# Packing the wait and the places of four steps into one word of a count matrix

**Profile.** The page is one execution under the profiler, slowest core; times in us unless marked ns, Lnnn a source line. Parts: engine busy times, 40 slices in busy tenths (PEclk is TensorE's granted clock), DMA queues, the critical chain, the costliest instruction groups (busy, mean ns, idle before and its releaser), DMA issues. The chain is left out here.

```text
span 4656.7 us, 75358 instructions
## 1 busy us (share of the span) xinstructions
PE 3951.4 (85%) x20467; PEld 3164.8 (68%) x20468; DVE 2394.6 (51%) x7328; ACT 1043.9 (22%) x3006; POOL 1820.3 (39%) x1831
## 2 busy tenths in 40 slices
PE   6567999999989878876999999794999998565579
PEld 4235888888879757653888888543777777455455
DVE  6794111114442365444565555577788886444444
ACT  3761000000015410000333333100222222122222
POOL 0000000000005357776545554364555662777740
PEclk8789999999989989998999999896999999767779
DMA  2433444445532254443223232373222231678730
GB/s 63 166 152 114 140 138 125 127 127 164 155 95 70 91 158 123 131 139 106 76 65 75 74 80 68 77 173 97 72 73 80 83 90 41 206 235 250 238 114 22
DMA packets 342674, 544.02 MB, mean 117 GB/s; under 512 B 73324, under 2 KB 221086, under 8 KB 342220
## 3 DMA queue, kind: packets, MB, share of 16 engines
q1 hardware_dynamic: 222456, 292.60, 21.0%
q0 software_dynamic: 87136, 223.97, 17.3%
q10 hardware_dynamic: 32884, 25.07, 1.8%
HBM read 415.53 MB, written 125.77 MB: 116 GB/s over the span
## 5 line engine op out<-in xcount | busy, mean ns | idle before, releaser
L1490 POOL DMA_INDIRECT rows<-table,src_c x784 | 747.2, 953 | 519.5 <-issue 232.7
L2261 POOL DMA_INDIRECT rows<-expert_rows,vectors_t x56 | 54.1, 966 | 1379.3 <-POOLq L70 1308.8
L1490 POOL DMA_INDIRECT rows<-attention_table,src_c x392 | 427.8, 1091 | 321.0 <-PE bank L1681 154.1
L3078 POOL DMA_INDIRECT rows<-table,src_c x392 | 370.6, 945 | 202.9 <-issue 111.5
L1681 PE MATMUL bank<-rows,sel 128*125 x1536 | 421.8, 389 | 26.8 <-SPq L1502 13.4
L3129 DVE TENSOR_TENSOR_SCAN weights_t<-scratch,weights_t,bank 128x512 f32<-128x512 bf16 x196 | 240.2, 1267 | 255.2 <-PE bank L3161 255.2
L1550 DVE TENSOR_TENSOR y<-bank,y 125x256 f32 (+1 forms) x366 | 155.5, 425 | 396.2 <-PE bank L1681 391.1
L3161 PE MATMUL bank<-ident,rows 128*128 128x128 f32 x784 | 159.4, 370 | 214.6 <-DMA rows<-table,src_c 212.4
L1681 PEld LDWEIGHTS bank<-rows,sel 128*125 128x125 f32 x1536 | 261.4, 193 | 54.2 <-issue 33.7
L3161 PEld LDWEIGHTS bank<-ident,rows 128*128 128x128 f32 x784 | 127.6, 192 | 242.6 <-DMA rows<-table,src_c 214.1
L1679 PEld LDWEIGHTS bank<-ident 128*125 128x125 f32 x920 | 157.6, 189 | 154.3 <-SPq L1507 135.7
(11 more groups left out here) (590 smaller groups left out, 8100.6 us busy)
## 6 DMA issues: line engine op xcount, KB each, us to landing
scanned<-weights_t SPq DMA_DIRECT2D x98, 512.0 KB, 3.8
sel<-edge_counts SPq DMA_DIRECT2D x141, 312.5 KB, 2.8
ht<-edge_counts SPq DMA_DIRECT2D x141, 312.5 KB, 2.8
edge_counts<-weights_t SPq DMA_DIRECT2D x25, 1562.5 KB, 5.7
scratch<-edge_counts SPq DMA_DIRECT2D x93, 312.5 KB, 2.8
scratch<-src_rows SPq DMA_DIRECT2D x98, 256.0 KB
rows<-table,src_c POOLq DMA_INDIRECT x1176, 3.3
scratch<-bars SPq DMA_DIRECT2D x98, 128.0 KB, 4.6
```

Source lines behind the costliest of these rows:

```text
L1490: pool.indirect_dma_start(out=m.rows[:, n * GW:n * GW + table.shape[1]], out_offset=None, in_=table, in_offset=bass.IndirectOffsetOnAxis(a ...
L3078: pool.indirect_dma_start(out=tile(g % RG, s), out_offset=None, in_=table, in_offset=bass.IndirectOffsetOnAxis(ap=m.src_c[:, t:t + 1], axi ...
```

**Old kernel.**

- median of 3 runs: 4658.09 us (4653.09 to 4658.89)
- the profiled execution's own time: 4658.49 us
- its span in the trace: 4656.7 us
- mean granted TensorE clock: 0.928
- steps of the count matrix in the trace: from 107 to 396 us
- matmuls of these steps seen in the trace: 548

**Task.**

```python
deg = jax.ops.segment_sum(ones, dst, num_segments=n)
inv_deg = jnp.where(deg > 0, 1.0 / jnp.maximum(deg, 1.0), 0.0)[:, None]
for l in range(3):
    agg = jax.ops.segment_sum(h[src], dst, num_segments=n) * inv_deg
    h = h @ W_self[l] + agg @ W_neigh[l] + bias[l]
    ...
```

**Patch.** In `word`, each group of four steps now has one integer: the place of step k of the group (0 to 3, times 512) stands at bit 9 + 2k, and the count of emptied banks to wait for stands above at bit 17. Before, each step had an integer of its own. TensorE loads 137 integers instead of 548, still 16 at a time: 9 loads instead of 35. It takes each place out by a shift and a mask. In `until`, two windows share an integer, the second at bit 10; ScalarE loads 79 instead of 157, which is 5 loads instead of 10. VectorE's preparation of the words has two more links of small size. The steps, the rings, the banks and the stores are as before.

```diff
+        WAIT_AT = 9 + 2 * TOGETHER
...
-            nc.vector.memset(until_f[:, WINDOWS - 1:WINDOWS], float(STEPS)).then_inc(S("until_f"), 1)
+            nc.vector.memset(until_f[:, WINDOWS - 1:2 * PAIRS], float(STEPS)).then_inc(S("until_f"), 1)
             dve.wait_ge(S("until_f"), 2)
-            nc.vector.tensor_copy(until, until_f).then_inc(S("until"), 1)
+            pair_of = until_f.rearrange("p (w n) -> p w n", n=2)
+            nc.vector.scalar_tensor_tensor(until, pair_of[:, :, 1], 1024.0, pair_of[:, :, 0], ALU.mult, ALU.add).then_inc(S("until"), 1)
...
-            c = Chain(dve, S("word_steps"), 0, 4)
+            of_four = lambda ap, k: ap[:, k:STEPS:TOGETHER]
+            c = Chain(dve, S("word_steps"), 0, 4 + TOGETHER - 1)
             c.link(nc.vector.tensor_copy(whole, window[0:1, :]))
             c.link(nc.vector.tensor_scalar(low, whole, HELD - 1, None, ALU.bitwise_and))
             c.link(nc.vector.tensor_copy(row[2], low))
-            c.link(nc.vector.tensor_scalar(row[2], row[2], 512.0, 4096.0, ALU.mult, ALU.add))
+            c.link(nc.vector.tensor_scalar(word_f, of_four(window[0:1, :], TOGETHER - 1), 1.0, float(1 << WAIT_AT), ALU.add, ALU.mult))
+            for k in range(TOGETHER - 1):
+                c.link(nc.vector.scalar_tensor_tensor(word_f, of_four(row[2], k), float(512 << 2 * k), word_f, ALU.mult, ALU.add))
             c.end()
-            nc.vector.scalar_tensor_tensor(word.rearrange("p (g k) -> p g k", k=TOGETHER)[:, :, 0], window[0:1, TOGETHER - 1:STEPS:TOGETHER], 4096.0,
-                                           row[2][:, 0:STEPS:TOGETHER], ALU.mult, ALU.add).then_inc(S("word"), 1)
-            nc.vector.tensor_scalar(word.rearrange("p (g k) -> p g k", k=TOGETHER)[:, :, 1:TOGETHER],
-                                    row[2].rearrange("p (g k) -> p g k", k=TOGETHER)[:, :, 1:TOGETHER], -4096.0, None, ALU.add).then_inc(S("word"), 1)
+            last = TOGETHER - 1
+            nc.vector.scalar_tensor_tensor(word, of_four(row[2], last), float(512 << 2 * last), word_f, ALU.mult, ALU.add).then_inc(S("word"), 1)
...
             for w in range(WINDOWS):
-                if w % LOAD == 0:
-                    n, at = min(LOAD, WINDOWS - w), w % (2 * LOAD)
-                    act.reg_load(registers[at:at + n], until[:, w:w + n])
-                act.wait_ge(S("stepped"), act.snap(registers[w % (2 * LOAD)]) & 1023)
+                pair, second = divmod(w, 2)
+                if pair % LOAD == 0 and not second:
+                    n, at = min(LOAD, PAIRS - pair), pair % (2 * LOAD)
+                    act.reg_load(registers[at:at + n], until[:, pair:pair + n])
+                both = act.snap(registers[pair % (2 * LOAD)])
+                act.wait_ge(S("stepped"), (both >> 10) & 1023 if second else both & 1023)
...
             for v in range(STEPS):
-                if v % LOAD == 0:
-                    n, at = min(LOAD, STEPS - v), v % (2 * LOAD)
-                    pe.reg_load(registers[at:at + n], word[:, v:v + n])
-                if v % TOGETHER == 0:
-                    packed = pe.snap(registers[v % (2 * LOAD)])
-                    pe.wait_ge(S("freed"), (packed >> 12) & 255)
-                    pe.wait_ge(S("hot"), v // TOGETHER + 1)
-                    place_of = packed & 4095
-                else:
-                    place_of = pe.snap(registers[v % (2 * LOAD)], min_val=0, max_val=(HELD - 1) * 512)
+                four, k = divmod(v, TOGETHER)
+                if v % (LOAD * TOGETHER) == 0:
+                    n, at = min(LOAD, STEPS // TOGETHER - four), four % (2 * LOAD)
+                    pe.reg_load(registers[at:at + n], word[:, four:four + n])
+                if k == 0:
+                    packed = pe.snap(registers[four % (2 * LOAD)])
+                    pe.wait_ge(S("freed"), (packed >> WAIT_AT) & 255)
+                    pe.wait_ge(S("hot"), four + 1)
+                place_of = (packed >> 2 * k) & ((HELD - 1) * 512) if k else packed & ((HELD - 1) * 512)
```

More of the change, by code:

```diff
@@ L514, in adjacency @@
         spare.reset(keep=6 * 2 * D)
-        word = spare.take(STEPS)[0:1].bitcast(I32)
+        word, word_f = spare.take(STEPS // TOGETHER)[0:1].bitcast(I32), spare.take(STEPS // TOGETHER)[0:1]
         take = Arena(m.scratch, 8 * GT * TE).take
@@ L524, in adjacency @@
         past, window_number, lanes = take(4), take(4), take(4)
-        until_f, until = take(WINDOWS)[0:1], take(WINDOWS)[0:1].bitcast(I32)
+        PAIRS = -(-WINDOWS // 2)
+        until_f, until = take(2 * PAIRS)[0:1], take(PAIRS)[0:1].bitcast(I32)
         take = Arena(m.ht_flat, 4 * 4 * NB).take
@@ L555, in _ @@
             pool.iota(numbers, pattern=[[1, WINDOW * BLOCKS]], base=-(WINDOW * BLOCKS // 2), channel_multiplier=0, **exact).then_inc(S("numbers"), 1)
-            pool.iota(until_f, pattern=[[1, WINDOWS]], base=1, channel_multiplier=0, **exact).then_inc(S("numbers"), 1)
+            pool.iota(until_f, pattern=[[1, 2 * PAIRS]], base=1, channel_multiplier=0, **exact).then_inc(S("numbers"), 1)
         @block.sync
@@ L695, in _ @@
                 ins.then_inc(S("laid"), 1)
-            pe.wait_ge(S("word"), 2)
+            pe.wait_ge(S("word"), 1)
             for v in range(STEPS):
-                if v % LOAD == 0:
-                    n, at = min(LOAD, STEPS - v), v % (2 * LOAD)
-                    pe.reg_load(registers[at:at + n], word[:, v:v + n])
-                if v % TOGETHER == 0:
-                    packed = pe.snap(registers[v % (2 * LOAD)])
-                    pe.wait_ge(S("freed"), (packed >> 12) & 255)
-                    pe.wait_ge(S("hot"), v // TOGETHER + 1)
-                    place_of = packed & 4095
-                else:
-                    place_of = pe.snap(registers[v % (2 * LOAD)], min_val=0, max_val=(HELD - 1) * 512)
+                four, k = divmod(v, TOGETHER)
[7 more added lines that the diff above has]
+                place_of = (packed >> 2 * k) & ((HELD - 1) * 512) if k else packed & ((HELD - 1) * 512)
                 to = nc.s_assert_within(place_of, 0, (HELD - 1) * 512, skip_runtime_bounds_check_because="a window's place")
```

**Predicted.** No engine bounds the count stage alone; VectorE is busy 240.1 of 289 us, leaving 49 us to win. First stretch 19 us plus second stretch 5 us make 24 us: 4658 - 24 = 4634 us, range 4622 to 4649 us.

**Effect.** Change in run time: -0.33%.

| | before | after |
|---|---|---|
| median | 4658.89 us (4653.09 to 4666.35, 7 runs) | 4643.40 us (4640.60 to 4646.78, 7 runs) |
| ratio after to before | | 0.9967 (95% interval 0.9957 to 0.9977) |
| span in the trace | 4656.7 us | 4644.9 us |
| first and last start of a matmul of the 548 steps | 107.4 and 395.0 us | 108.5 and 379.2 us |
| stage (the difference of the two) | 287.6 us | 270.7 us |

The change made the kernel 15.5 us faster (4658.89 - 4643.40), 0.33%. The traced execution of the changed kernel took 4646.78 us, 3.4 us above its median, so the spans differ by only 11.8 us. The stage's gain is also read from what follows: the first load of the next stage was issued at 402.41 us before and at 386.54 us after, 15.9 us earlier, although the steps began 1.1 us later.

A forecast was written before the change was run, and what follows sets the result against it.

The forecast's parts named there:

- That VectorE's idle time is all there is to win: Count stage: of 289 us VectorE is busy 240.1 us, so the 49 us between are the most that can be won.
- ScalarE's loads: Count stage: ScalarE loses 5 of 10 loads at about 4 us; three in the first stretch, about 11 us.
- TensorE's 26 loads: Count stage: 26 of 35 loads go; ten at 2 us in the first stretch, about 20 us; later ones of 1.1 us mostly hidden.
- The shifts and masks replace register operations that were already there ... nothing on the path: TensorE's steps and the words' preparation: shifts replace existing operations, two added links are short and fall while TensorE multiplies; no cost.
- The way to a slower kernel that the forecast named: Removed loads lay under other waits, remaining loads grow, shifts add 20 ns on 548 steps, 11 us: 4669 us; slower, chance 0.02.
- Two thirds of a load's time on the path: First stretch: of 31 us of removed loads two thirds count, 19 us; the rest falls into other waits or is caught up.
- Later stages start earlier by the same amount: After the count stage: later stages start earlier by what the stage gains, together 24 us.

**Why the prediction was right in its time, and the step that failed.**

The forecast was 4634 us, 24 us less than before, in a range from 4622 to 4649 us. The kernel took 4643.4 us against 4658.9 us, 15.5 us less (ratio 0.9967, interval 0.9957 to 0.9977). The time lies in the range; the gain was put too high, by a term that was left out.

**The main cause: fewer stops of two sequencers.** Loading 16 words into registers holds an engine's sequencer for 1.1 us or more, and the engine starts nothing meanwhile. TensorE's loads went from 35 to 9 (63.9 to 17.0 us in sum), ScalarE's from 10 to 5 (45.3 to 24.6 us). The count stage, from the first start of its 548 matmuls to the last, went from 287.6 to 270.7 us. With ScalarE's half alone it took 280.7 us, with TensorE's alone 277.9 us: 6.9 + 9.7 = 16.6 us of the 16.9 us. With 35 loads of up to 16 words put back into the changed kernel it took 293.3 us and the kernel 4660.9 us: the gain was gone, though ScalarE still had five loads.

**That VectorE's idle time is all there is to win: it fits.** VectorE builds the one-hot tiles for about 240 us of the count stage. Its waits for TensorE in it fell from 46.8 to 30.0 us, by 16.8 us, which is what the stage lost.

**ScalarE's loads: right.** The forecast counted 11 us for the three that go in the first stretch (until 260 us, by when 252 of the 548 matmuls had begun), two thirds of it on the path, so 7 us. With ScalarE's half alone these matmuls took 7.5 us less, and the whole stage 6.9 us less. Over the whole of it 20.8 us of loads were gone and a third of that came back, so the share of two thirds holds by luck.

**TensorE's 26 loads: right in the first stretch, too low behind it.** The forecast counted 13 us for them in the first stretch, and 5 us later for everything. Loads put back into the changed kernel, all at multiples of four words, cost 12.9 us in the first stretch and 9.7 us behind it, together 22.6 us (293.3 against 270.7 us); the kernel's own time grew by 17.5 us.

**"The shifts and masks replace register operations that were already there ... nothing on the path": the step that failed.** They added 822 register operations on TensorE's sequencer, 959 + 548 instead of 685 on the step's matmul and its place, 54.3 us of its time instead of 28.4. Four matmuls at the full clock took 1.31 us instead of 1.02 us. With 35 loads of up to 16 words and ScalarE's five in both, the kernel with the packed words and shifts took 4660.9 us and the one without 4648.3 us; the stage was 12.6 us longer, the time 12.6 us longer, or 10.2 us when each is set against the kernel before that was timed beside it. The forecast had this term at nothing; a cost of this size would account for the 8.5 us between the 24 us forecast and the 15.5 us measured. The way to a slower kernel that the forecast named had priced the shifts at 11 us, close to this. It failed in holding that the loads lay under other waits and that those left would grow: TensorE's took 1.8 us each on average before and 1.9 us after.

The two sizes belong to one order: the shifts come in at 35 loads (12.6 us lost), then 26 loads go (22.6 us won), and the 10.0 us that are left are what the packed words of TensorE give on top of ScalarE's half (280.7 - 270.7 us); without it they gave 9.7 us. No run has nine loads without the shifts, so what the shifts cost with nine is not measured. One run bears on it: with the shifts moved ahead of the waits, and copies of the places into registers on top, four matmuls took 1.02 us again and the stage stayed at 271.9 us, though its five times, from 4636.86 to 4645.92 us, leave room for some us of gain. So the gap between two matmuls is not shown to be what costs, and whether it is the sequencer's whole work or a slower recovery after a long stop stays open.

**Two thirds of a load's time on the path: it isn't a share.** The kernel before, loading four words 137 times instead of 16 words 35 times, had 71.3 us of loads instead of 63.9 us and a stage 18.8 us shorter (4639.7 us). The changed kernel with 35 loads of four words had 20.2 us of loads instead of 17.0 us and a stage 10.5 us shorter (4631.5 us). Stops of 0.33 to 0.93 us cost the stage less than their length: in the first of these kernels VectorE was busy 239.4 of 268.8 us, so the 71.3 us of loads cost at most 29.4 us. In the second VectorE still waited 19.7 us for TensorE, against 30.0 us. One of 3.5 us can have a tail: after such a load at 141 us TensorE's next eight matmuls ran at a granted clock of 0.52, 0.41 us from one start to the next, no faster than VectorE makes steps, so nothing was caught up. How much of the gain goes through the ring of 16 steps and the four banks and how much through the clock, no run separates.

**Later stages start earlier by the same amount: right within the scatter.** Stage 16.9 us, whole kernel 15.5 us. The two added links of the words' preparation left no trace: the first matmul began between 103.5 and 108.7 us in all ten kernels, with them or without.

**What to carry to other kernels.**

Where a data-dependent loop loads its parameters into registers, look at the duration of one load in the sequencer's rows before packing the data: on this kernel, loads of four words instead of 16 gave 19 us, and moving ScalarE's list to a multiple of 64 bytes gave 21.6 us (4659.1 to 4637.5 us), each more than the packing's 15.5 us and each a change of one or two lines. Whether the two add wasn't tried. Price unpacking as work of the engine that does it, operation by operation, even where each takes only some 36 ns. When a stage is read from one trace, hold it against the medians of several kernels before splitting single microseconds. When an experiment puts a cost back, compare the durations that it really got: one of ours put back short loads for long ones, and another had four loads that began at no multiple of 16 bytes.

**What the runs showed of the hardware that I had not expected.**

- A register load's time goes with its words: TensorE's of 4 words took 0.33 us, of 9 words 0.87 us, of 16 words 1.10 us, with the DMA engines idle. During a store at 370 to 396 GB/s, 4 words took 0.93 us and 16 words 3.5 us. The Trainium skill, "SBUF — State Buffer", section Terms, says that DMA and engine accesses of SBUF cannot conflict, since they have separate ports. For register loads the measurement decides: they took three times as long during stores. What they share with the stores, no run here shows.
- A start that is no multiple of 16 bytes more than triples it in the cases met: TensorE's 16 words from word 121 of a list took 3.81 us with the DMA engines idle, from multiples of four words of the same list 1.10 us. Ten loads of ScalarE fell from 3.95 to 1.08 us in the median when their list moved from 8 bytes past a multiple of 16 to a multiple of 64 bytes. The same page, section Specifications, gives SBUF lines of 16 bytes and a penalty for each line more. These runs agree in direction, but by that figure such a load of 64 bytes touches five lines instead of four, an estimate, and it takes over three times as long. Whether 16 bytes are enough for ScalarE wasn't tried.
- Equal sums of loads are not worth the same: for ScalarE, 20.8 us less of loads by halving their number gave 6.9 us of the stage (three of the five that stayed were of 5.2 to 6.3 us), 30.2 us less by the address gave 22.2 us.
